# A third of the rounded exponentials of an attention stage, made on VectorE instead of ScalarE

### What is the reference?

```python
q, k = (l2norm(q) * 4, l2norm(k) * 4)               # 16 heads of q, one of k
sim = jnp.einsum('bhid,bjd->bhij', q, k)
sim = jnp.where(causal_mask, max_neg, sim)
attn = softmax(sim, axis=-1)
out = jnp.einsum('bhij,bjd->bhid', attn, v)
```

### What does the change do?

At the steps k with k % 3 = 2, in tiles that have four key blocks or more, ScalarE no longer writes `ph`. It writes `pr` alone, and VectorE copies `pr` to `ph`, which rounds it to fp32r, ahead of its subtraction. A semaphore of its own, `ph_cast`, counts these copies; TensorE and VectorE wait for it at those steps, and for `ph_ready` at the others.

```diff
+CAST_FROM = 4
+CAST_EVERY = 3
...
+        ph_cast = sem("ph_cast")
...
+        def cast_step(k):
+
+            return steps[k][0] % TPB + 1 >= CAST_FROM and k % CAST_EVERY == CAST_EVERY - 1
+
+        casts = list(itertools.accumulate(int(cast_step(k)) for k in range(N_STEPS)))
+
+        def high_wait(eng, k):
+
+            if cast_step(k):
+                eng.wait_ge(ph_cast, casts[k])
+            else:
+                eng.wait_ge(ph_ready, k + 1 - casts[k])
...
-                    nc.scalar.activation(ph[:, k % RING, :], S[k % AHEAD][:], ACT.Exp, scale=SIM_SCALE).then_inc(ph_ready, 1)
+                    if not cast_step(k):
+                        nc.scalar.activation(ph[:, k % RING, :], S[k % AHEAD][:], ACT.Exp, scale=SIM_SCALE).then_inc(ph_ready, 1)
                     nc.scalar.activation(pr[:, k % RING, :], S[k % AHEAD][:], ACT.Exp, scale=SIM_SCALE)\
                         .then_inc(p_ready, 1)
...
                     dve.wait_ge(p_ready, k + 1)
-                    dve.wait_ge(ph_ready, k + 1)
                     if k >= RING:
                         dve.wait_ge(pv_done, k - RING + 1)
+                    if cast_step(k):
+                        nc.vector.tensor_copy(ph[:, k % RING, :], pr[:, k % RING, :]).then_inc(ph_cast, 1)
+                    high_wait(dve, k)
                     nc.vector.tensor_tensor(pl[:, k % RING, :], pr[:, k % RING, :], ph[:, k % RING, :].bitcast(F32),
                                             ALU.subtract).then_inc(pl_ready, 1)
...
-                pe.wait_ge(ph_ready, k + 1)
+                high_wait(pe, k)
                 nc.tensor.matmul(o, vhi[:, vs, 0:DH + 1], ph[:, k % RING, :], start=j == 0, stop=False)
```

### Where does the old version spend its time?

One profiled execution on the slowest core, in us unless ns is written; L12 is line 12 of the kernel. 1 busy time (PEld: TensorE's weight loads), 2 busy tenths in 40 slices (PEclk: granted clock), 3 DMA queues, 4 the chain that ended last, 5 costly groups with the idle time before them and its releaser, 6 DMA issues.

```text
span 983.9 us, 14761 instructions
## 1 busy us (share of the span) xinstructions
PE 904.5 (92%) x4604; PEld 694.3 (71%) x4604; DVE 617.0 (63%) x1447; ACT 562.3 (57%) x1112; POOL 223.8 (23%) x239
## 2 busy tenths in 40 slices
PE   6699898999999897999989899999878599999996
PEld 5467676777777675776766677777667488888885
DVE  4666758667859677678676678787677533233321
ACT  2487767677867676668667577676534122222221
POOL 4112421302212121222213143112210322322221
PEclk9799999999999999899999999999978899999999
DMA  8910000020000000000000001400222100000000
GB/s 279 296 43 1 1 1 1 1 86 1 1 1 1 1 1 1 1 1 1 1 1 1 6 12 57 143 1 1 86 86 90 55 22 22 25 27 27 27 17 9
DMA packets 23338, 35.36 MB, mean 36 GB/s; under 512 B 1920, under 2 KB 19201, under 8 KB 23265
## 3 DMA queue, kind: packets, MB, share of 16 engines
q1 hardware_dynamic: 20256, 26.54, 8.8%
q0 software_dynamic: 2592, 6.71, 2.1%
q10 hardware_dynamic: 416, 1.18, 0.3%
HBM read 21.41 MB, written 13.41 MB: 35 GB/s over the span
## 4 chain that ended last, share of the span: by engine, by line
PE 51%; DVE 7%; issue 5%; ACT 2%; POOL 1%; DVEq 0%; ACTq 0%; POOLq 0%
PE W L1518 7%; PE S L1495 5%; PE O L1495 5%; PE W L1407 3%; PE O L1316 3%; PE O L1313 3%; PE S L1298 3%; PE O L1314 3%; PE S L1297 3%; PE W L1449 2%; PE W L1375 2%; PE W L1429 2%; PE S L1332 1%; PE W L1437 1%; PE W L1421 1%
## 5 line engine op out<-in xcount | busy, mean ns | idle before, releaser
L1043 DVE TENSOR_TENSOR pl<-pr,ph 128x512 fp32r<-128x512 f32 x288 | 200.4, 698 | 69.5 <-ACT pr L806 62.6
L805 ACT ACTIVATE ph<-S 128x512 fp32r<-128x512 f32 x288 | 173.8, 603 | 107.5 <-PE S L1298 104.9
L806 ACT ACTIVATE pr<-S 128x512 f32<-128x512 f32 x288 | 172.9, 600 | 0.0
L1313 PE MATMUL O<-ph,vhi 128*65 128x512 f32 x288 | 144.5, 502 | 0.0
L1316 PE MATMUL O<-pl,vhi 128*65 128x512 f32 x288 | 116.1, 403 | 10.2 <-DVE pl L1043 10.0
L1298 PE MATMUL S<-qT,kT 128*128 128x512 f32 x288 | 115.4, 401 | 0.0
L1314 PE MATMUL O<-ph,vlo 128*65 128x512 f32 x288 | 114.8, 398 | 0.0
L1297 PE MATMUL S<-qT,kT 128*128 128x512 f32 x288 | 114.2, 397 | 0.0
L677 POOL TENSOR_TENSOR rs<-ri,half 128x1 f32<-128x1 f32 x48 | 36.0, 751 | 279.8 <-DVE ri L939 279.8
L914 ACT ACTIVATE gate<-S 128x512 f32<-128x512 f32 x38 | 20.6, 596 | 101.1 <-PE S L1495 101.1
L700 POOL TENSOR_TENSOR rn<-ssc,half 128x17 f32<-128x17 f32 x16 | 54.6, 3411 | 95.9 <-DVE ssc L1074 95.7
(11 more groups left out here) (179 smaller groups left out, 1714.2 us busy)
## 6 DMA issues: line engine op xcount, KB each, us to landing
sorted_rows<-pad_row SPq DMA_DIRECT2D x8, 1028.0 KB, 14.5
raw<-in_w_v SPq DMA_DIRECT2D x16, 512.0 KB, 4.4
wps<-in_w_proj SPq DMA_DIRECT2D x4, 1024.0 KB, 9.4
wqkv<-in_wqkv_t ACTq DMA_DIRECT2D x1, 1152.0 KB, 6.7
wout<-in_wout_t SPq DMA_DIRECT2D x1, 1024.0 KB, 10.0
xall<-in_x SPq DMA_DIRECT2D x1, 1024.0 KB, 10.8
xall<-in_x SPq DMA_DIRECT2D x1, 768.0 KB, 8.1
wrb<-in_wr_t SPq DMA_DIRECT2D x1, 512.0 KB, 8.5
```

Of the source, the lines that this page charges most:

```text
L805: nc.scalar.activation(ph[:, k % RING, :], S[k % AHEAD][:], ACT.Exp, scale=SIM_SCALE).then_inc(ph_ready, 1)
L806: nc.scalar.activation(pr[:, k % RING, :], S[k % AHEAD][:], ACT.Exp, scale=SIM_SCALE)\
L1043: nc.vector.tensor_tensor(pl[:, k % RING, :], pr[:, k % RING, :], ph[:, k % RING, :].bitcast(F32), ALU.subtract).then_inc(pl_ready, 1)
L1313: nc.tensor.matmul(o, vhi[:, vs, 0:DH + 1], ph[:, k % RING, :], start=j == 0, stop=False)
```

### How long did it take before?

| | before |
|---|---|
| median of 3 runs | 984.73 us (984.34 to 988.41) |
| span of the profiled execution | 983.9 us |
| TensorE (PE) busy | 904.5 us (92%) |
| VectorE (DVE) busy | 617.0 us (63%) |
| ScalarE (ACT) busy | 562.3 us (57%) |
| GpSimd (POOL) busy | 223.8 us (23%) |

### What happened to the run time?

New time over old: 1.0069, so slower.

The kernel after took 992.31 us (median of 6 runs, 990.51 to 995.61), the kernel before 984.74 us beside it; the ratio is 1.0069, 95% interval 1.0047 to 1.0090. It is slower by 0.7%. The forecast of 986 us had the direction, and its range of 979 to 993 us holds the time with 0.7 us to spare. Of its three outcomes the likeliest (within 0.5%, chance 0.50) did not come; slower by over 0.5% had 0.28.

What follows compares the result with a forecast made beforehand. TensorE was taken to bound the touched tiles; its waits for VectorE growing by 2 to 5 us, less about 2 us returned from ScalarE's late `pr`, gave 986 us, range 979 to 993 us.

Steps and rivals of the forecast that it cites:

- its three outcomes: Whole kernel: faster by over 0.5% chance 0.22, within 0.5% 0.50, slower by over 0.5% 0.28.
- VectorE's load in the large tiles: In the large tiles, VectorE's load rises from about 0.8 to about 0.9, still below TensorE's.
- The sum's largest term: Growth of TensorE's waits for VectorE as its queue gets fuller, put at +2 to +5 us.
- That TensorE bounds these tiles: In the tiles the change touches, TensorE is the bound: busy 50.00 of 50.00 us from 600 to 650 us.
- The copy at 0.4 to 0.6 us: Each of 80 added VectorE copies of 128x512, estimated between two measured operations; 32 to 48 us in all.
- ScalarE's 48 us: 80 exponentials of 603 ns taken from ScalarE, 48 us in all, nearly all off the path.
- about 2 us to come back: Estimated gain of about 2 us where ScalarE's late `pr` had held up `pl`.
- TensorE's waits would grow by 2 to 5 us: TensorE's 12.7 us of waits for VectorE in three rows grow by a sixth to two fifths.
- latency hardly changes: At one cast step, one exponential, a copy and a subtraction replace two exponentials and a subtraction; latency about the same.
- The way to the other side: VectorE idles 57.6 us for `pr`; early `pr` at every third step could free the chain, about 977 us; no separate chance.

### Why the prediction held in its range, and which of its terms was too small

**What happened.** The change swaps 34.7 us of ScalarE's busy time for 34.0 us of VectorE's. In this kernel the two are not worth the same. I count the steps: the time from the last product of the first attention step to that of the last step, in one profile of each kernel. Beside it stands how long TensorE was at its lower clock level (1.2 GHz) between 40 and 700 us.

| kernel | steps, us | against before | at the lower clock, us |
|---|---|---|---|
| before | 659.0 | | 32 |
| ScalarE's exponentials left out at the 80 steps, nothing added | 656.9 | -2.1 | 39 |
| 80 copies added on VectorE, ScalarE as before | 668.5 | +9.5 | 24 |
| both halves together, TensorE not waiting for `ph` | 664.8 | +5.8 | 27 |
| the change (two profiles) | 664.3, 664.7 | +5.3, +5.7 | 28, 31 |

The main cause of the slowdown is the copies' time in VectorE's queue: on top of the relief they cost 7.9 us (664.8 - 656.9), 23% of their 34.4 us. The clock makes no part of this loss. The kernels of the table that have copies stood at the lower level for less time than before. Between the relief and both halves together the lower level differs by 12 us, of which at most half is lost time; so at one and the same clock the copies would cost 7.9 to about 14 us, by my estimate. By the timed runs the copies alone make the kernel slower by 1.06% (0.71 to 1.41), the relief alone makes it faster by 0.19% (0.01 to 0.36), and the change is slower by 0.69% and 0.57% in two series. GpSimd shows no part in it: it was busy for 215.3 us after and 223.8 us before, with 239 instructions in both, and no wait of TensorE from 60 to 720 us ends with it.

**Why VectorE's average was misleading.** The forecast put VectorE's load in the large tiles at about 0.9, still below TensorE's. As an average it is below: 84.84 of 100 us from 600 to 700 us. But VectorE's work comes in long unbroken runs. In one of them, before, it has no idle time over about 0.15 us from 485.80 to 502.03 us; after, the same run goes from 486.15 to 503.80 us. The busy time of each engine in these two stretches, before and then after (us; PE, PEld, DVE, ACT, POOL):

```profile
485.80:502.03 16.23, 15.08 (x86) 11.43 (x85) 15.61 (x35) 13.71 (x27) 5.80 (x6) 1.00 0.00 0
```

```profile
486.15:503.80 17.65, 15.33 (x86) 11.31 (x85) 16.93 (x38) 12.85 (x25) 5.91 (x6) 1.00 0.00 0
```

VectorE did 35 instructions before and 38 after; the three more are three copies, 1.27 us:

```profile
486.15:503.80 17.65, 1.27 (x3) 1.00 0.00 0
```

The run is 1.42 us longer for them. TensorE did 86 matmuls in both, and its busy time hardly differs (15.08 and 15.33 us); its idle time goes from 1.15 to 2.32 us. ScalarE was busy 0.86 us less and nothing came of it. At the end of that run stands the product that waits. TensorE's line in the timeline, before and then after (start, length, instruction, idle time before it):

```profile
501.03 0.63 PE L1385 MATMUL W<-ident,qn 128*128 128x128 f32 x4 [1.15 <-DVE sc L1141]
```

```profile
502.80 0.63 PE L1406 MATMUL W<-ident,qn 128*128 128x128 f32 x4 [2.30 <-DVE sc L1162]
```

And the end of VectorE's run before that product, after the change:

```profile
499.56 0.42 DVE L1062 CAST ph<-pr 128x512 fp32r<-128x512 f32 x1
500.01 0.69 DVE L1064 TENSOR_TENSOR pl<-pr,ph 128x512 fp32r<-128x512 f32 x1
500.62 0.41 DVE L964 TENSOR_SCALAR z<-xall,mv,rs 128x256 f32<-128x256 f32 x1
500.94 0.68 DVE L1064 TENSOR_TENSOR pl<-pr,ph 128x512 fp32r<-128x512 f32 x1
501.66 0.48 DVE L1160 TENSOR_REDUCE mx<-W 128x4 f32<-128x308 f32 x1
502.17 0.48 DVE L1162 TENSOR_TENSOR sc<-W,mx 128x308 f32<-128x308 f32 x1
```

It is not `pl` that TensorE waits for. A transpose for another tile needs a PSUM bank; VectorE frees it with `sc`, which stands behind the copy and four other instructions. A copy that enters a run of 16 us delays what is behind it in that run, also some steps later. The same wait in the other kernels bears this out: it is 1.1 us before and with the relief alone, and 2.0 to 2.3 us in every kernel with copies.

```profile
PE W L1401 <- DVE sc L1157: 1.1, 1, 1.1
PE W L1405 <- DVE sc L1161: 2.3, 1, 2.3
PE W L1409 <- DVE sc L1165: 2.2, 1, 2.2
PE W L1412 <- DVE sc L1168: 2.0, 1, 2.0
```

The first row is the relief alone, the second both halves without TensorE's wait for `ph`. The third has the copies behind the subtraction of their step; there the loss over the relief alone was 6.4 us of steps, most of the 7.9, and about two thirds by the timed runs. The last has the copies at steps chosen for VectorE's idle time within 2.5 us (always one of three neighbours). Only two copies fell into this run there, and the wait is nearly as long; its steps took 665.1 us, and it was slower than before by 0.79% (0.56 to 1.02).

**The forecast, step by step.**

- The number: the forecast was 986 us, 1.3 us above before, and the kernel took 7.6 us more than before. That the range held it owes something to luck. The sum's largest term with nothing coming back, +5 us, gives 989.7 us; the rest up to 993 us was margin.
- That TensorE bounds these tiles, and that what little it waits ends with VectorE: right. The longest waits of after are again for `pl`, `qT`, `qn`, and the new one for `ph` is VectorE's too.
- The copy at 0.4 to 0.6 us by estimate: 0.43 us measured, near the lower end.
- That ScalarE's 48 us lie nearly all off the path, with about 2 us to come back: the relief alone gave 2.1 us in the steps, with more time at the lower clock, and 1.5 us in the timed medians. By busy time it was 34.7 us and not 48, as exponentials overlap: in a pair at 630 us before, the second starts 0.49 us behind the first, and each lasts 0.59 us.
- That TensorE's waits would grow by 2 to 5 us, as VectorE's queue gets fuller: the direction and the place were right, and this term was too small. The copies cost 7.9 us on top of the relief. The term was sized as a sixth to two fifths of the 12.7 us of waits in three rows (`pl`, `qT` and `qn`, one of each). All of TensorE's rows for VectorE from 60 to 720 us come to 29.0 us before, 27.0 with the relief alone and 33.0 after. Nor does a sum of waits say how close to late all the other results were; no row of before gives the 23% of the copies' time that came through.
- That latency hardly changes at a step whose `ph` VectorE makes: the rival that TensorE suffers because `ph` comes from a busier engine was tested by taking that wait away, with everything else of the change kept. The steps took 664.8 us, as with it. The 3.0 us that stand under waits for `ph` in the profile of after gave nothing back: without them TensorE's waits for `pl`, which follows in the same queue, rose from 6.6 to 11.7 us.
- The way to the other side, that an early `pr` frees a chain behind VectorE's 57.6 us of waits for ScalarE and brings the time down to 977 us: with the relief alone those waits went from 62.6 to 54.4 us over the whole span, and 2.1 us of steps came of it. After the change, from 60 to 720 us, they are 28.7 us ahead of the subtraction and 8.0 us ahead of the copy, and the kernel is slower all the same: much of that idle time was only filled.

```profile
DVE pl L1064 <- ACT pr L825: 28.7, 33, 2.6
```

Both halves together, as measured, are +5.8 us, which is 990.5 us on 984.74; the timed median is 1.8 us above that, within the interval of the ratio (989.4 to 993.6 us). The two halves run apart don't add up to it: +9.5 - 2.1 is +7.4 us. Either a copy costs more where ScalarE's second exponential still stands ahead of it, or the clock makes the gap; no run here tells these apart.

The Trainium skill, "Perfetto Trace Analysis", section "Optimizing Scalar/DVE Operations", says that VectorE is the faster place for an operation that has a performance mode, but that with VectorE saturated work may better go to ScalarE. Here VectorE was at about 0.8 and yet the faster copy (430 ns for 600 ns) lost; the runs agree with the second half of that advice if "saturated" is read over stretches such as the 16 us above and not over a tile.

**What stays open.** Whether copies spread by the long runs of VectorE, with none inside them, would keep the relief's 2.1 us was not tried. Nor is it shown for each of the 80 copies which result carried its delay: one case, 1.15 us, is shown above, and the loss as a whole by the runs. What the swap would cost at one and the same clock stays an estimate.

### To carry to other kernels

Before moving work to an engine that is 80% busy, look for the longest stretch in which it has no gap, and for what TensorE needs from behind such a stretch; an average over a tile hides both. A wait row tells who was last, not what removing the cause returns: the relief took 8.2 us off VectorE's waits for ScalarE and gave 2.1 us, and taking away the 3.0 us wait for `ph` gave nothing. Split a swap into its two halves and run each alone; here the halves (+9.5 and -2.1 us) told in two runs why the whole lost, though they don't add up to it exactly. And compare the time at the lower clock before reading a difference of 2 us.

### What did the runs show of the hardware?

- The rounding copy from float32 to fp32r within SBUF, 128x512, took 430 ns with `pr` as its source and 474 ns with a weight tile, each by the mean of 80; why the two differ is open. A subtraction of the same size took 696 to 706 ns.
- The start of the first step moved between 37.0 and 42.0 us among profiles of kernels that are the same up to there, whereas the time from the first to the last step agreed within 0.4 us in the one kernel that was profiled twice. Effects of half a per cent are better read from the latter.
- Between 40 and 700 us TensorE stood at the lower clock level for 24 to 39 us, and the time differed between kernels of nearly the same TensorE work: 32 us before, 39 us with 80 exponentials fewer on ScalarE, 24 us with 80 copies more on VectorE. With the exponentials fewer, from 505.0 to 508.6 us, TensorE was busy throughout, at a granted clock of 0.53.
